# Moving the addresses of three groups of matmul operands in a fused attention and feed-forward kernel

**Profile.** How to read it: one execution, slowest core, us unless ns; L and a number is a source line. 1 busy time by engine, 2 the same in 40 slices (tenths; PEclk the granted TensorE clock), 3 DMA queues, 4 the chain that set the end, 5 groups by cost and what they waited for, 6 DMA issues and landing times. The chain is left out here.

```text
span 2353.9 us, 52891 instructions
## 1 busy us (share of the span) xinstructions
PE 2298.1 (98%) x21158; PEld 2034.5 (86%) x21158; DVE 1365.3 (58%) x1982; ACT 367.8 (16%) x620; POOL 608.6 (26%) x405
## 2 busy tenths in 40 slices
PE   6999999999999999999999699999999999999998
PEld 5999898989898989898989488888888888888887
DVE  4345454545454545454546667667766667666664
ACT  3011111111111111111111121111111111111111
POOL 1112121212121212121211233333333333333333
PEclk9999999999999999999999799999999999999999
DMA  6311111111111111111110276555555555555553
GB/s 211 100 48 45 49 47 47 43 51 43 52 43 51 43 52 43 51 43 51 43 51 15 72 211 197 187 182 191 192 190 178 192 192 191 180 191 190 191 184 114
DMA packets 173532, 261.58 MB, mean 111 GB/s; under 512 B 29557, under 2 KB 112501, under 8 KB 173173
## 3 DMA queue, kind: packets, MB, share of 16 engines
q1 hardware_dynamic: 173372, 259.06, 33.8%
HBM read 172.74 MB, written 86.25 MB: 110 GB/s over the span
## 5 line engine op out<-in xcount | busy, mean ns | idle before, releaser
L807 PE MATMUL qkv_ps<-y_hi,w_hi 128*128 128x256 f32 x2048 | 580.0, 283 | 8.5 <-issue 4.7
L807 PE MATMUL qkv_ps<-y_lo,w_hi 128*128 128x256 f32 x2048 | 572.8, 280 | 0.0
L807 PE MATMUL qkv_ps<-y_hi,w_lo 128*128 128x256 f32 x2048 | 571.4, 279 | 0.0
L807 PEld LDWEIGHTS qkv_ps<-y_hi,w_hi 128*128 128x128 f32 x2048 | 384.8, 188 | 19.3 <-issue 9.2
L1201 PE MATMUL ffn_ps<-signs,conv_lo 128*128 128x512 f32 x1024 | 401.4, 392 | 0.0
L1201 PE MATMUL ffn_ps<-signs,conv_hi 128*128 128x512 f32 x1024 | 401.3, 392 | 0.0
L807 PEld LDWEIGHTS qkv_ps<-y_lo,w_hi 128*128 128x128 f32 x2048 | 385.0, 188 | 0.8
L807 PEld LDWEIGHTS qkv_ps<-y_hi,w_lo 128*128 128x128 f32 x2048 | 385.0, 188 | 0.0
L1043 POOL TENSOR_TENSOR win_lo<-win,win_hi 128x1032 fp32r<-128x1032 f32 x64 | 170.1, 2658 | 635.0 <-ACT win_hi L1068 635.0
L413 POOL TENSOR_TENSOR y_lo<-y_sum,y_hi 128x512 fp32r<-128x512 f32 x128 | 162.5, 1291 | 652.5 <-ACT y_hi L479 652.5
L1143 DVE SCALAR_TENSOR_TENSOR result<-ffn_ps,scale_sb,x_res 128x512 f32<-128x512 f32 x128 | 147.3, 1150 | 155.6 <-PE ffn_ps L1201 155.6
(11 more groups left out here) (132 smaller groups left out, 3125.3 us busy)
## 6 DMA issues: line engine op xcount, KB each, us to landing
x_sb<-in_x_dram SPq DMA_DIRECT2D x64, 512.0 KB, 3.1
x_res<-in_x_dram SPq DMA_DIRECT2D x64, 512.0 KB, 4.2
x_d<-x SPq DMA_DIRECT2D x64, 512.0 KB, 3.0
win<-x_d SPq DMA_DIRECT2D x512, 64.0 KB, 2.9
x_res<-x_d SPq DMA_DIRECT2D x64, 512.0 KB, 5.2
out_dram<-result SPq DMA_DIRECT2D x64, 512.0 KB, 3.0
vals_d<-vals SPq DMA_DIRECT2D x64, 256.0 KB, 2.7
vals_in<-vals_d SPq DMA_DIRECT2D x64, 256.0 KB, 3.2
```

The lines of the kernel that those rows point to most:

```text
L807: last = pe.matmul(qkv_ps[i % 2][:, half * 2 * P:(half + 1) * 2 * P], w[:, h, cols], y[:, slot, h, :], start=(n == 0), stop=(n == 3 * HC - 1))
```

**Starting point.**

| what | value |
|---|---|
| median of three runs | 2353.11 us |
| the profiled execution | 2355.66 us, its span 2353.9 us |
| TensorE matmuls busy | 2298.1 us, 98% of the span |
| VectorE / ScalarE / GpSimd busy | 58% / 16% / 26% |
| mean granted clock of TensorE | 0.991 |
| chain that ended last, back to about 1330 us | feed-forward matmuls 20%, output projection 14%, convolution 8% |
| one matmul of V, mean by the page | 408, 395 and 395 ns |
| one matmul of the feed-forward, mean by the page | 392 ns |

**Task.**

```python
# x [128, 64, 1024]; y = x mixed over its 64 rows by a matrix of its own for each batch, plus a bias
qkv = y @ w_qkv.T + b_qkv                     # w_qkv [1536, 1024]: Q, K and V, 512 columns each
scores = jnp.einsum('bhfc,bhtc->bhft', k, q)  # 8 heads of 64
scores = jnp.where(causal[None, None], scores, MASKED_BIAS)
attn = jax.nn.softmax(scores, axis=-2)
vals = jnp.einsum('bhft,bhfc->bhtc', attn, v)
x = x + vals @ w_o.T + b_o                    # w_o [1024, 512]
c = conv1d(x, weight, 9 taps, 4 groups) + ctx + bias
x = x + scale * (c @ (kernel * 2.0 - 1.0))    # kernel [1024, 1024] of booleans: signs of +1 and -1
```

**Change tried.** V's part of the weights gets tensors of its own, 32 bytes further on, and unused space is put ahead of y and ahead of the convolution's parts. All tensors are per partition; the sizes below are in four-byte elements.

```diff
+GRAIN = 8
+LEAD = 112
+TRAIL = 80
...
-            w_hi = weights.enter_context(nc.sbuf_tensor("w_hi", [P, HC, QKV], F32R))
-            w_lo = weights.enter_context(nc.sbuf_tensor("w_lo", [P, HC, QKV], F32R))
+            w_hi = [weights.enter_context(nc.sbuf_tensor("wqk_hi", [P, HC, 2 * PART], F32R))]
+            w_lo = [weights.enter_context(nc.sbuf_tensor("wqk_lo", [P, HC, 2 * PART], F32R))]
+            weights.enter_context(nc.sbuf_tensor("grain", [P, GRAIN], F32))
+            w_hi.append(weights.enter_context(nc.sbuf_tensor("wv_hi", [P, HC, PART], F32R)))
+            w_lo.append(weights.enter_context(nc.sbuf_tensor("wv_lo", [P, HC, PART], F32R)))
...
-        sb("weights_rest", [P, 2 * HC * QKV - (2 * HP * HID + 4 * GROUPS * P + 2 * HP * P + 2 * HID)])
+        sb("weights_rest", [P, 2 * HC * QKV + 2 * GRAIN - (2 * HP * HID + 4 * GROUPS * P + 2 * HP * P + 2 * HID)])
+        sb("lead", [P, LEAD])
         mask = sb("mask", [P, SEQ])
...
-            return w[:, 4 * half:4 * half + 4, f * P:(f + 1) * P]
+            part, col = (w[0], f * P) if f < 2 * PART // P else (w[1], f * P - 2 * PART)
+            return part[:, 4 * half:4 * half + 4, col:col + P]
...
-                            for w, y in ((w_hi, y_hi), (w_hi, y_lo), (w_lo, y_hi)):
+                            for w, y in ((w_hi[0], y_hi), (w_hi[0], y_lo), (w_lo[0], y_hi)):
...
-                        for y, w in ((y_hi, w_hi), (y_hi, w_lo), (y_lo, w_hi)):
-                            last = pe.matmul(qkv_ps[e][:, :], y[:, slot, h, e * P:(e + 1) * P], w[:, h, 2 * PART:3 * PART],
+                        for y, w in ((y_hi, w_hi[1]), (y_hi, w_lo[1]), (y_lo, w_hi[1])):
+                            last = pe.matmul(qkv_ps[e][:, :], y[:, slot, h, e * P:(e + 1) * P], w[:, h, :],
...
         convb_sb = sb("convb_sb", [P, 2, BG, GC])
+        sb("trail", [P, TRAIL])
         conv_hi = sb("conv_hi", [P, 2, PH, BG, GC], F32R)
```

**After the run.** Change in run time: -0.37%.

| kernel | median us | runs | lowest to highest |
|---|---|---|---|
| before | 2354.32 | 6 | 2351.19 to 2357.15 |
| changed | 2345.57 | 6 | 2344.98 to 2346.17 |

The ratio is 0.9963, with a 95% interval of 0.995 to 0.9976: the kernel became faster by 8.75 us in the medians. The profiled executions differ a little more, with spans of 2353.9 us and 2343.3 us.

What follows compares the result with a forecast made beforehand. The prediction took TensorE, busy for 98% of the span, as the bound in both blocks. V's 9.7 us and the feed-forward's 4.9 us sum to 14.6 us, discounted to a forecast of 2341 us, between 2335 and 2356 us.

Steps and rivals of the forecast that it cites:

- TensorE bounds, and every nanosecond of a matmul reaches the end: Both blocks: TensorE busy for 98% of the span, all savings on the path, since VectorE is busy for 58% only.
- V at 227 ns, 9.7 us: First block: V's 1,536 matmuls fall from 233.3 ns to the projection's 227 ns, 6.3 ns each, 9.7 us in all.
- The feed-forward at 227 ns, 4.9 us: Second block: the feed-forward's 2,048 matmuls fall from 229.4 ns to 227 ns, 2.4 ns each, 4.9 us in all.
- The sum and the discount: Whole kernel: full sum 14.6 us, discounted because V runs beside other traffic and its distance may have another cause; 2341 us.
- The way to a slower kernel, Q and K at the convolution's 120 ns, 2363 us: Q and K's shorter rows meet y badly, costing 14.7 us against 4.9 us regained: about 2363 us; slower had 0.08.

Runs made afterwards that it cites:

- V's part alone: The changed kernel without the space ahead of the convolution's parts, so conv_hi and conv_lo lie 192 bytes above signs again: 2351.28 us, ratio 0.9979.
- the convolution's part alone: The kernel before with 80 elements of unused space ahead of the convolution's parts, V's weights still 32 bytes below y: 2351.47 us, ratio 0.9979.

**Why the prediction was right.**

**The main cause.** The prediction put the change down to where the two operands of a matmul lie, and that was it. How far apart the two operands of a large matmul lie in a partition, modulo 256 bytes, alters how fast such matmuls follow one another. V's weights went from 32 bytes below y, its stationary operand, to no distance, and its matmuls from one every 233.1 ns to one every 228.2 ns; the feed-forward's stationary operand went from 192 bytes above its moving one to none, and its matmuls from 229.5 to 227.5 ns. In the sums over the whole traces that is 6.3 us and 4.3 us of a TensorE that is busy for 98% of the span, and the medians fell by 8.75 us, from 2354.32 to 2345.57 us. With V's part alone the kernel took 2351.28 us, with the convolution's part alone 2351.47 us, against 2355.04 us before. With V in its own tensors but 32 bytes below y again, its spacing was 233.2 ns: the distance does it, not the layout.

**TensorE bounds, and every nanosecond of a matmul reaches the end.** That held in the main: V and the feed-forward lost 10.6 us, and the span went from 2353.9 to 2343.3 us. The exact match is partly luck, as the convolution's sum fell by 2.2 us (a lower clock and a wait in the execution of before) and those of Q and K and of the projection rose by as much together. The reason given, VectorE's busy share of 58%, doesn't carry it: TensorE did wait for VectorE to empty V's bank, 2.5 us before and 6.3 us after. The long distances at the start and the end of V's runs still came to nearly the same, 44.3 us before and 45.0 us after, but with V's part alone they were 47.0 us, and V's sum fell by 4.4 us in place of 6.3 us.

**V at 227 ns, 9.7 us.** The mechanism was right, the size too large. The term gave each of V's 1,536 matmuls a step from 233.3 ns to the projection's 227 ns. In the changed kernel the mean is 228.2 ns, since the first six or so of the 24 matmuls on one PSUM bank start 229 to 236 ns apart and only the later ones 227 ns. So the step was 4.9 ns in place of 6.3 ns, and 108 of the distances, at the start and the end of V's runs, are long ones that the step doesn't govern. The sum over the trace fell by 6.3 us.

**The feed-forward at 227 ns, 4.9 us.** This term was nearly right: 4.3 us came, with 32 matmuls going from 7.34 to 7.27 and 7.29 us.

**The sum and the discount.** The full sum of 14.6 us was discounted to a time of 2341 us, 12 us under the 2353.11 us known then. 8.75 us came, and the measured 2345.57 us lie inside the range of 2335 to 2356 us. The discount was made for the doubt whether the remainder is the cause, and that doubt didn't come true; that it brought the forecast nearer was luck, since what it covered in fact was the mis-sized term of V.

**The way to a slower kernel, Q and K at the convolution's 120 ns, 2363 us.** It didn't happen: with their shorter rows Q and K are at 117.4 ns (117.2 before), 1.0 us in all. Even this isn't the rows' doing, as with the same rows and V's weights 32 bytes below y again Q and K took 117.0 ns. In the traces with V's weights 32 bytes below y they take 117.0 to 117.2 ns, in those with V's at y's remainder and their own still 32 below 117.4 to 117.5 ns; what links the two is open. But the cost was close by. With Q and K's weights at y's remainder too, their spacing was 119.9 ns and the sum of their distances 752.9 us in place of 737.6 us, and the span rose to 2355.5 us, over the 2353.9 us of before: all that V and the feed-forward gain was lost again. Keeping those weights 32 bytes off is what lets the change pay.

**What was only half known.** The prediction reckoned with remainders by 512 bytes. With V and the convolution's parts 256 bytes off, both stayed as fast as with none (227.8 and 227.5 ns), with 128 bytes they took 232.4 and 232.8 ns and the span was 2366.3 us. So 256 bytes fit as the period and 128 don't, as far as these few distances tell. And with every address moved by 32 bytes and all distances kept, all spacings stayed within 0.1 ns, so the place of the operands, as far as such a shift tests it, doesn't matter.

**What to carry to other kernels.**

Where TensorE is the bound and streams of weight load and matmul run back to back, compare the distance between the starts of neighbours for equal shapes; differences of 2% between them can come from addresses alone, and a few unused bytes ahead of a tensor are a change of one line. Set the distance between the stationary and the moving operand for each shape by a run: of the distances tried here, none modulo 256 bytes was best with 512 moving columns and worst with 256. Any tensor added or resized ahead of such an operand shifts it, so pin the remainders before comparing versions. And judge such a change by the spacing of its matmuls before its time: with every address moved by 32 bytes the spacings were the changed kernel's to 0.1 ns, and the span of that one execution was still 7.0 us longer.

**What the runs showed of the hardware.**

The spacing by the distance between the operands (address of the stationary minus that of the moving one, modulo 256 bytes), all at the full granted clock for nearly the whole span, weights of 128 columns of float32r:

| moving columns, family | distance, bytes | spacing, ns |
|---|---|---|
| 512, V | 32 | 233.1 to 233.2 |
| 512, V | 0 | 227.8 to 228.2 |
| 512, V | 128 | 232.4 |
| 512, feed-forward | 192 | 229.3 to 229.5 |
| 512, feed-forward | 0 | 227.5 |
| 512, feed-forward | 128 | 232.8 |
| 256, Q and K | 224 (32 below) | 117.0 to 117.5 |
| 256, Q and K | 32 | 118.3 |
| 256, Q and K | 0 | 119.9 |

In the trace of the changed kernel the weight load of a V matmul, 188 ns in the mean, starts with the matmul ahead of it (both at 626.16 us) and runs while that one streams, so both read the same partitions at once. That these two reads get in each other's way by their phase, and the phase turns with the shape, would give such a table, but it is only argued. The Trainium skill, "SBUF — State Buffer", section "Who interferes with whom", gives TensorE two independent read ports, one for the moving operand and one for the weight load, and names the pair of ports that VectorE shares with GpSimd as the only cause of contention. The traces show an effect of the addresses all the same: with nothing changed but the address of the stationary `conv_hi` and `conv_lo` (and of `result`, which TensorE doesn't read), the feed-forward's matmuls moved from 229.5 to 227.5 ns; at 128 bytes, with other distances altered too, they took 232.8 ns. The measurement decides here; what inside the chip makes it was not tried. Each run also moved an operand against all other tensors and not only against its partner, so that the partner is the tensor that counts rests on two families, V and the feed-forward, agreeing on what is fast.

One thing is unexplained: with 128 bytes the projection, whose own operands hadn't moved, took 5.47 us for 24 matmuls in place of 5.44 us. In the whole trace the excess sits in the first eight or so behind the feed-forward's last (235.5 ns for the first, 233.3 and 232.0 ns for the fourth and fifth), while from the ninth on they take their 227 ns. So in that run what slowed the feed-forward reached a few matmuls into the next family.
